# Attention and expert kernel on one core: the causal mask moves from TensorE matmuls into VectorE's row-minimum pass, and the exponential reads SBUF

## The chip, the cores and the metric

One core of a Trainium2 chip runs the whole program. The metric is the device time of one execution in microseconds (us); the kernel before was timed three times: 696.82, 697.52 and 697.78 us, median 697.52.

## The reference

Input x has 2 batches of 1024 tokens of width 128. The tokens are layer-normalised (xn); from xn come a causal attention with 16 heads of width 64 and a mixture of 64 experts (top 3, at most 64 tokens an expert). Note that in the scores the row index is k and the softmax runs over q:

```python
scores = jnp.einsum('bach,baCh->bacC', k, q)
masked = jnp.where(causal, scores, jnp.float32(-MASK_VAL))
attn = jax.nn.softmax(masked / np.float32(np.sqrt(D_HEAD)), axis=-1)
z = jnp.einsum('bacC,baCh->bach', attn, v)
out = jnp.einsum('aeh,bach->bce', W_O, z)
...
x = x + s * g        # s: attention of xn, g: silu of the expert output of xn
```

## The kernel before, in words

The heads go in 8 pairs. A pair is one call of body(p, kind) on every engine: kind "first" for pair 0, "second" for pair 1, "mid" (a hardware loop) for pairs 2 to 6, "last" for pair 7, and "end" for what is left over. A pair has 32 steps (ITEMS). Step t is one item: batch b, row tile i of 128 rows (0 to 7) and head h, in the order b, i, h; its score tile is 128 x 128(i+1), so the causal triangle is left out but for the diagonal block.

What an item passes through:

- scores (lines 585 to 601, TensorE): two fp16 matmuls for each 512 columns (L597, L598) into one of two PSUM tiles ps_s, then one bf16 matmul (L600) of an identity with a 128x128 triangular mask, accumulated on the diagonal block. The scores are scaled by -1/8, and the mask adds +1.25e9, so that a row *minimum* is wanted. Before the matmuls TensorE waits for the exponential of item t-2, which frees the PSUM tile (L590).
- minima (L1023 to L1027, VectorE): a tensor_reduce of the PSUM tile to row_min.
- exponentials (L757 to L768, ScalarE): exp(row_min - x) from PSUM into probs, an SBUF tile with four slots, with the row sum as accumulator output. It waits for the minimum and for the transposes of item t-4, which free the slot.
- transposes (L603 to L614, TensorE): at step t+2 the blocks of probs are transposed against ident into ps_t, in chunks of up to four. VectorE copies out the first chunk of items with i of 4 or more (first_chunk, L1041), ScalarE the last chunk of each item (L785).

Beside these every step has "misc" uses from a table written by hand (MIDDLE, FIRST, FINAL): projections of q, k and v for the next half (L554, L558), probabilities times v (L661), the output projection (L669), the transposed reciprocals (L640), and for the experts the token transpose (tok, L676), first layer (up, L680), transposed hidden layer (hidT, L686) and second layer (down, L693). They share two PSUM tiles ps_m; VectorE and ScalarE empty them. Each engine runs in the order of the program: on TensorE scores(s), transposes(s-2), uses of s; on VectorE minima(s), first_chunk(s-2), reciprocals, uses of s; on ScalarE exponentials(s), chunk(s-2), uses of s.

In pair 0 VectorE also routes the tokens: pieces of route() hang behind steps 0 to 14 (ROUTING), and at step 14 "slots" gives to_slot (L981). Then GpSimd scatters xn into slots_dram with 48 indirect DMAs (L521), SyncE loads the first tokens and weights for the experts (load_up, L364 to L368), and TensorE needs them for ("tok", 0) at step 8 of pair 1 (L676). Pairs 1 to 6 have five expert units each and the last pair two, of which the last "down" is at step 11 of pair 7. When all results are stored (L482), GpSimd gathers them with 48 indirect DMAs (L526 to L532), VectorE sums and finishes (L997 to L1017), and SyncE stores.

GpSimd makes the constants at the start: ident, ident_b, mask, earlier, ones_b, iota_e (L497 to L510), and signals consts.

Of the kernel before, what the change touches and what calls it, by code (L numbers as in the profile page):

```python
# [43 lines left out]
BF16 = mybir.dt.bfloat16  # L44
U32 = mybir.dt.uint32
ALU = mybir.AluOpType
ACT = mybir.ActivationFunctionType
AX_X = mybir.AxisListType.X

P = 128  # L50
B, S, D = 2, 1024, 128
# [4 lines left out]
E, CAP, HID, K = 64, 64, 512, 3  # L56
HB = HID // P
EPS = 1e-5
MASKED = 1e10 / 8
SCALE = -1.0 / 8  # L60
GRP = 4
W4 = GRP * P
# [11 lines left out]
def row_tile(t):  # L74

    return t // (2 * ROWS), (t % (2 * ROWS)) // 2, t % 2
# [83 lines left out]
def build(nc, x, wq, wk, wv, wo, gate_w, gate_b, w1, b1, w2, b2, out):  # L160
# [6 lines left out]
    with ExitStack() as ctx:  # L167
        def sb(name, shape, dt=F32):
            return ctx.enter_context(nc.sbuf_tensor(name, shape, dt))
# [4 lines left out]
        def sem(name):  # L174
            return ctx.enter_context(nc.semaphore(name))
# [5 lines left out]

        ident = sb("ident", [P, P])
        ident_b = sb("ident_b", [P, P], BF16)
        mask = sb("mask", [P, P], BF16)
        earlier = sb("earlier", [P, P], BF16)
        ones_b = sb("ones_b", [P, P], BF16)
        iota_e = sb("iota_e", [P, E])

        xn = sb("xn", [P, TILES, D])  # L190
        xT_hl = sb("xT_hl", [P, 2, B * S], F16)
# [38 lines left out]
        gate_sum = sb("gate_sum", [P, TILES, 1])  # L230
        to_slot = sb("to_slot", [P, TILES * K], U32)
        from_slot = sb("from_slot", [P, TILES * K], U32)

        hid_flat = hid[:, :, :].rearrange("p a b -> p (a b)")
        hot = w1_sb[:, :, :, :].rearrange("p a b c -> p (a b c)").rearrange("p (t k e) -> p t k e", t=TILES, k=K)
# [49 lines left out]
        stacked = [sem(f"stacked{b}") for b in range(B)]  # L285
        hi_ready = sem("hi_ready")
        scores_ready = sem("scores_ready")
        min_ready = sem("min_ready")
        exp_ready = sem("exp_ready")
        rec_made = sem("rec_made")  # L290
# [200 lines left out]
        @block.gpsimd  # L491
        def _(pool):
            def link(n, ins):
                ins.then_inc(pool_chain, 1)
                pool.wait_ge(pool_chain, n)

            pool.memset(ident[:, :], 0.0)  # L497
            pool.memset(ident_b[:, :], 0.0)
            pool.memset(mask[:, :], MASKED)
            pool.memset(earlier[:, :], 1.0)  # L500
            pool.memset(ones_b[:, :], 1.0)
            link(1, pool.memset(iota_e[:, :], 0.0))
            diagonal = dict(compare_op=ALU.not_equal, fill=1.0, base=0, pattern=[[-1, P]], channel_multiplier=1)
            above = dict(compare_op=ALU.is_gt, fill=0.0, base=0, pattern=[[1, P]], channel_multiplier=-1)
            pool.affine_select(out=ident[:, :], in_=ident[:, :], **diagonal)
            pool.affine_select(out=ident_b[:, :], in_=ident_b[:, :], **diagonal)
            pool.affine_select(out=mask[:, :], in_=mask[:, :], **above)
            pool.affine_select(out=earlier[:, :], in_=earlier[:, :], **above)
            pool.iota(iota_e[:, :], pattern=[[1, E]], base=0, channel_multiplier=0,
                      allow_small_or_imprecise_dtypes=True).then_inc(consts, 1)  # L510
            pool.memset(zeros, 0.0).then_inc(zero_set, 1)

            pool.wait_ge(xn_ready, TILES)
            pool.memset(s_acc[:, :, :], 0.0).then_inc(acc_zero, 1)

            pool.wait_ge(zero_filled, 64)
            pool.wait_ge(routed, 1)
            for t in range(TILES):
                for k in range(K):
                    n = t * K + k  # L520
                    pool.indirect_dma_start(slots, bass.IndirectOffsetOnAxis(ap=to_slot[:, n:n + 1], axis=0),  # L521
                                            xn[:, t, :], None, bounds_check=E * CAP - 1,
                                            oob_is_err=False).then_inc(scattered, 16)

            for e in range(MID_FFN):
                pool.wait_ge(y_stored[e], 16 * (PAIRS - 2 + (e < LAST_FFN)))  # L526
            for t in range(TILES):
                for k in range(K):
                    n = t * K + k
                    pool.indirect_dma_start(gathered[t // GRP][:, t % GRP, k, :], None, results,  # L530
                                            bass.IndirectOffsetOnAxis(ap=from_slot[:, n:n + 1], axis=0),
                                            bounds_check=E * CAP - 1, oob_is_err=False).then_inc(got[t // GRP], 16)  # L532
# [3 lines left out]
        def _(pe):  # L536
# [45 lines left out]
            def body(p, kind):  # L582
                steps = PLAN[kind][0]

                def scores(t):
                    b, i, h = row_tile(t)
                    if t % (ITEMS // 2) == 0:
                        pe.wait_ge(stacked[b], 192 * (p + 1))
                    if kind != "first" or t >= 2:
                        pe.wait_ge(exp_ready, p * ITEMS + t - 1)  # L590
                    rows = slice(P * i, P * i + P)
                    n = P * (i + 1)
                    for c in range(0, n, W4):
                        cols = slice(c, min(c + W4, n))
                        o = ps_s[t % 2][:, cols]
                        has_diagonal = cols.stop == n
                        pe.matmul(o, k_hh[b][:, h, rows], q_hl[b][:, h, cols], start=True, stop=False)  # L597
                        last = pe.matmul(o, k_ll[b][:, h, rows], q_hl[b][:, h, cols], start=False,  # L598
                                         stop=not has_diagonal)
                    last = pe.matmul(ps_s[t % 2][:, P * i:n], ident_b[:, :], mask[:, :], start=False, stop=True)  # L600
                    last.then_inc(scores_ready, 1)

                def transposes(p, t):  # L603
# [107 lines left out]
        def _(act):  # L711
# [42 lines left out]
            def body(p, kind):  # L754
                steps = PLAN[kind][0]

                def exponentials(t):  # L757
                    b, i, h = row_tile(t)
                    n = P * (i + 1)
                    act.wait_ge(min_ready, p * ITEMS + t + 1)  # L760
                    if t >= SLOTS:
                        act.wait_ge(t_ready, p * CHUNKS + CHUNK[t - SLOTS, row_tile(t - SLOTS)[1] // GRP] + 1)
                    elif kind != "first":
                        u = ITEMS + t - SLOTS
                        act.wait_ge(t_ready, (p - 1) * CHUNKS + CHUNK[u, 1] + 1)
                    act.activation(probs[:, t % SLOTS, 0:n], ps_s[t % 2][:, 0:n], ACT.Exp,  # L766
                                   bias=row_min[:, t % 4:t % 4 + 1], scale=-1.0,
                                   accum_out=row_sum[:, b, i, h, :]).then_inc(exp_ready, 1)  # L768

# [97 lines left out]
        def _(dve):  # L867
# [46 lines left out]
                                      ALU.subtract).then_inc(xT_low, 1)  # L914

            statistics(0)
            normalise(0)
            low_weights(0)
# [100 lines left out]
            def body(p, kind):  # L1020
                steps = PLAN[kind][0]

                def minima(t):  # L1023
                    b, i, h = row_tile(t)
                    dve.wait_ge(scores_ready, p * ITEMS + t + 1)
                    dve.tensor_reduce(row_min[:, t % 4:t % 4 + 1], ps_s[t % 2][:, 0:P * (i + 1)], AX_X,  # L1026
                                      ALU.min).then_inc(min_ready, 1)  # L1027

                def first_chunk(p, t):

# [113 lines left out]
```

## Time and profile before

| | us |
|---|---|
| three timed runs, median (lowest, highest) | 697.52 (696.82, 697.78) |
| span of the profiled execution | 696.7 |
| TensorE busy | 630.2 (90%) |
| VectorE busy | 443.5 (64%) |
| ScalarE busy | 435.8 (63%) |
| GpSimd busy | 100.1 (14%) |
| chain that ended last, by engine | PE 69%, POOL 12%, DVE 8%, issue 6%, DMA 2%, ACT 2% |

The profiled execution has no time of its own beside its span, 696.7 us; the median is 0.8 us above it. In the profile PE is TensorE's matmuls, PEld its weight loads, DVE is VectorE, ACT ScalarE, POOL GpSimd, SP SyncE. Times of one instruction overlap with those of the next on its engine, matmuls above all, so that what a matmul costs is read from start to start, in the chain. The chain goes back from the last instruction to what released it at each step.

### The profile page before, as it was taken

How to read it: one execution, taken by the hardware profiler on the slowest of the kernel's cores; microseconds unless marked ns; L12 is line 12 of the kernel's file. 1: busy time of each engine (PE TensorE's matmuls, PEld its weight loads, DVE VectorE, ACT ScalarE, POOL GpSimd, SP SyncE). 2: the span in 40 equal slices, each digit the busy share in tenths (PEclk: the TensorE clock that was granted, in tenths of full speed). 3: DMA queues.
4: the chain of work that ended last, by engine and by line, in shares of the span. 5: the costliest groups of instructions: out<-in, count | busy, mean ns of one | idle time of the engine just before them, and what ended most of it. 6: DMA issues, size and time to landing. Idle time of an engine off the chain costs nothing.

```text
span 696.7 us, 15188 instructions
## 1 busy us (share of the span) xinstructions
PE 630.2 (90%) x4888; PEld 407.9 (59%) x4888; DVE 443.5 (64%) x834; ACT 435.8 (63%) x1032; POOL 100.1 (14%) x113
## 2 busy tenths in 40 slices
PE   3688998299999999999999999999999999998980
PEld 1555565155667756666667756666667756575540
DVE  7589574165756758475756758475756758466783
ACT  3365664256587656866587656866587756877540
POOL 2001777200000000000000000000000000017773
PEclk9699999589999999999999999999999999999995
DMA  3604140545650577145750477145750477126223
GB/s 98 205 1 99 38 119 16 149 102 172 169 177 18 129 217 212 60 115 149 191 174 18 125 231 197 57 121 145 191 172 21 124 230 189 45 82 180 52 54 83
DMA packets 66068, 85.82 MB, mean 123 GB/s; under 512 B 10280, under 2 KB 31164, under 8 KB 66032
## 3 DMA queue, kind: packets, MB, share of 16 engines
q1 hardware_dynamic: 62960, 80.84, 42.3%
q0 software_dynamic: 3072, 4.52, 2.6%
q8 instruction: 20, 0.33, 0.2%
q14 instruction: 16, 0.13, 0.1%
HBM read 53.54 MB, written 8.39 MB: 89 GB/s over the span
## 4 chain that ended last, share of the span: by engine, by line
PE 69%; POOL 12%; DVE 8%; issue 6%; DMA 2%; ACT 2%; POOLq 1%; SPq 0%; DVEq 0%; ACTq 0%
PE ps_t L612 14%; PE ps_m L661 14%; PE ps_s L597 8%; PE ps_s L598 7%; POOL slots_dram L521 6%; PE ps_m L680 5%; PE ps_m L693 5%; PE ps_m L554 4%; POOL w_sb L530 4%; PE ps_m L669 3%; PE ps_m L686 3%; PE ps_m L558 2%; POOL b_sb L530 2%; DVE row_min L1026 2%; PE ps_s L600 2%
## 5 line engine op out<-in xcount | busy, mean ns | idle before, releaser
L766 ACT ACTIVATE probs<-ps_s,row_min 128x128 f32<-128x128 f32 (+7 forms) x256 | 190.0, 742 | 221.0 <-DVE row_min L1026 218.7
L1026 DVE TENSOR_REDUCE row_min<-ps_s 128x1 f32<-128x128 f32 (+7 forms) x256 | 190.9, 754 | 58.8 <-PE ps_s L600 55.4
L612 PE MATMUL ps_t<-ident,probs 128*128 128x128 f32 x1152 | 177.9, 279 | 8.6 <-DVE probsT L1041 5.7
L612 PEld LDWEIGHTS ps_t<-ident,probs 128*128 128x128 f32 x1152 | 124.5, 142 | 32.0 <-issue 8.8
L597 PE MATMUL ps_s<-q_hl,k_hh 128*128 128x512 f16 (+3 forms) x384 | 127.7, 333 | 13.0 <-ACT probs L766 8.7
L661 PE MATMUL ps_m<-probsT,v_sb 128*64 128x512 f32 (+3 forms) x768 | 130.9, 490 | 0.3 <-ACT probsT L785 0.3
L598 PE MATMUL ps_s<-q_hl,k_ll 128*128 128x512 f16 (+3 forms) x384 | 121.8, 330 | 0.0
L785 ACT ACTIVATE probsT<-ps_t 128x128 f32<-128x128 f32 (+3 forms) x256 | 110.8, 433 | 2.6 <-PE ps_t L612 1.8
L530 POOL DMA_INDIRECT w_sb<-results_dram,from_slot x36 | 36.2, 1004 | 507.6 <-DMA results_dram<-y_sb 496.9
L661 PEld LDWEIGHTS ps_m<-probsT,v_sb 128*64 128x64 f32 x768 | 52.8, 137 | 77.6 <-issue 68.1
L1041 DVE COPY probsT<-ps_t 128x512 f32<-128x512 f32 x128 | 87.4, 683 | 6.2 <-PE ps_t L612 6.0
L901 DVE SCALAR_TENSOR_TENSOR parts<-ps_m,parts 128x512 f16<-128x512 f32 x64 | 42.1, 687 | 58.1 <-ACT parts L733 58.1
L597 PEld LDWEIGHTS ps_s<-q_hl,k_hh 128*128 128x128 f16 x384 | 38.3, 100 | 64.0 <-issue 24.0
L1070 DVE TENSOR_TENSOR z_sb<-ps_m,rec_rows 128x512 f32<-128x512 f32 x32 | 22.0, 689 | 64.4 <-PE ps_m L661 64.3
L600 PE MATMUL ps_s<-mask,ident_b 128*128 128x128 bf16 x256 | 56.8, 222 | 0.0
L521 POOL DMA_INDIRECT slots_dram<-xn,to_slot x48 | 46.8, 976 | 62.0 <-issue 62.0
L554 PE MATMUL ps_m<-xT_hl,w_hl 128*128 128x512 f16 x192 | 50.9, 395 | 2.1 <-DVE parts L901 1.3
L766 ACT ACTIVATION_READ_ACCUMULATOR probs<-ps_s,row_min 128x1 f32 x256 | 50.8, 198 | 0.0
L598 PEld LDWEIGHTS ps_s<-q_hl,k_ll 128*128 128x128 f16 x384 | 38.1, 99 | 20.8 <-issue 1.1
L733 ACT ACTIVATE parts<-ps_m 128x512 f16<-128x512 f32 x64 | 36.2, 604 | 4.8 <-PE ps_m L554 4.6
L669 PE MATMUL ps_m<-w_o,z_sb 128*128 128x128 f32 x256 | 34.4, 279 | 2.3 <-issue 2.3
L669 PEld LDWEIGHTS ps_m<-w_o,z_sb 128*128 128x128 f32 x256 | 30.9, 192 | 7.4 <-DVE tokT L1083 4.9
(94 smaller groups left out, 585.2 us busy)
## 6 DMA issues: line engine op xcount, KB each, us to landing
w_sb<-w_in SPq DMA_DIRECT2D x32, 512.0 KB, 3.7
w_sb<-w_in SPq DMA_DIRECT2D x64, 256.0 KB, 2.9
q_hl<-parts SPq DMA_DIRECT2D x64, 128.0 KB
k_hh<-parts SPq DMA_DIRECT2D x64, 128.0 KB
k_ll<-parts SPq DMA_DIRECT2D x64, 128.0 KB
b_sb<-b_in SPq DMA_DIRECT2D x64, 128.0 KB, 3.7
slots_dram<-w_sb SPq DMA_DIRECT2D x4, 512.0 KB, 4.1
tok<-slots_dram SPq DMA_DIRECT2D x32, 64.0 KB, 2.0
```

The source lines that it names most:

```text
L521: pool.indirect_dma_start(slots, bass.IndirectOffsetOnAxis(ap=to_slot[:, n:n + 1], axis=0), xn[:, t, :], None, bounds_check=E * CAP - 1, o ...
L530: pool.indirect_dma_start(gathered[t // GRP][:, t % GRP, k, :], None, results, bass.IndirectOffsetOnAxis(ap=from_slot[:, n:n + 1], axis=0) ...
L554: last = pe.matmul(ps_m[bank][:, :], w, x[:, at:at + W4], start=(m == 0), stop=(m == 2))
L597: pe.matmul(o, k_hh[b][:, h, rows], q_hl[b][:, h, cols], start=True, stop=False)
L598: last = pe.matmul(o, k_ll[b][:, h, rows], q_hl[b][:, h, cols], start=False, stop=not has_diagonal)
L612: last = pe.transpose(ps_t[n % 2][:, P * (j % GRP):P * (j % GRP) + P], probs[:, t % SLOTS, P * j:P * j + P], ident[:, :])
L661: last = pe.matmul(o[DH * h:DH * h + DH, off:W4], v_sb[b][:, j, DH * h:DH * h + DH], probsT[g][:, h, j, off:W4], start=(j == 0), stop=(j = ...
L669: last = pe.matmul(o[:, P * i:P * i + P], z_sb[:, g, P * i:P * i + P], w_o[:, :], start=True, stop=True)
L766: act.activation(probs[:, t % SLOTS, 0:n], ps_s[t % 2][:, 0:n], ACT.Exp, bias=row_min[:, t % 4:t % 4 + 1], scale=-1.0, accum_out=row_sum[: ...
L785: act.activation(probsT[g][:, h, GRP * g:i + 1, P * (i % GRP):P * (i % GRP) + P], ps_t[n % 2][:, 0:P * m].rearrange("p (a b) -> p a b", b= ...
L1026: dve.tensor_reduce(row_min[:, t % 4:t % 4 + 1], ps_s[t % 2][:, 0:P * (i + 1)], AX_X, ALU.min).then_inc(min_ready, 1)
L1041: dve.tensor_copy(probsT[1][:, h, 0:GRP, P * (i % GRP):P * (i % GRP) + P], ps_t[n % 2][:, :].rearrange("p (a b) -> p a b", b=P)).then_inc( ...
```

## The change

The mask becomes a row as wide as a score tile, mask_row (128 x 1024, bf16), zero but for the triangle in its last 128 columns. VectorE adds it to the scores in the same instruction that takes the minimum (tensor_tensor_reduce), and writes the masked scores, fp32, into the slot of probs; ScalarE takes the exponential there in place. TensorE no longer has the mask matmul, and its scores wait for the minimum of item t-2 (min_ready) instead of its exponential. The wait for a free slot of probs moves from ScalarE to VectorE, in the mid pairs with one increment of a new semaphore by VectorE ahead of each pass. VectorE waits once for the constants ahead of its first instruction; earlier, ones_b and iota_e now lie in the memory of b2_sb; ident_b is gone.

```diff
-        ident_b = sb("ident_b", [P, P], BF16)
-        mask = sb("mask", [P, P], BF16)
-        earlier = sb("earlier", [P, P], BF16)
-        ones_b = sb("ones_b", [P, P], BF16)
-        iota_e = sb("iota_e", [P, E])
+        mask_row = sb("mask_row", [P, S], BF16)
+        mask = mask_row[:, S - P:S]
...
+        b2_flat = b2_sb[:, :, :].rearrange("p a b -> p (a b)")
+        earlier = b2_flat[:, 0:64].bitcast(BF16)
+        ones_b = b2_flat[:, 64:128].bitcast(BF16)
+        iota_e = b2_flat[:, 128:128 + E]
...
-            pool.memset(ident_b[:, :], 0.0)
+            pool.memset(mask_row[:, 0:S - P], 0.0)
...
-            pool.affine_select(out=ident_b[:, :], in_=ident_b[:, :], **diagonal)
...
                     if kind != "first" or t >= 2:
-                        pe.wait_ge(exp_ready, p * ITEMS + t - 1)
+                        pe.wait_ge(min_ready, p * ITEMS + t - 1)
...
-                        last = pe.matmul(o, k_ll[b][:, h, rows], q_hl[b][:, h, cols], start=False,
-                                         stop=not has_diagonal)
-                    last = pe.matmul(ps_s[t % 2][:, P * i:n], ident_b[:, :], mask[:, :], start=False, stop=True)
+                        last = pe.matmul(o, k_ll[b][:, h, rows], q_hl[b][:, h, cols], start=False, stop=True)
                     last.then_inc(scores_ready, 1)
...
                     act.wait_ge(min_ready, p * ITEMS + t + 1)
-                    if t >= SLOTS:
-                        act.wait_ge(t_ready, p * CHUNKS + CHUNK[t - SLOTS, row_tile(t - SLOTS)[1] // GRP] + 1)
-                    elif kind != "first":
-                        u = ITEMS + t - SLOTS
-                        act.wait_ge(t_ready, (p - 1) * CHUNKS + CHUNK[u, 1] + 1)
-                    act.activation(probs[:, t % SLOTS, 0:n], ps_s[t % 2][:, 0:n], ACT.Exp,
+                    act.activation(probs[:, t % SLOTS, 0:n], probs[:, t % SLOTS, 0:n], ACT.Exp,
...
+            dve.wait_ge(consts, 1)
             statistics(0)
...
                     dve.wait_ge(scores_ready, p * ITEMS + t + 1)
-                    dve.tensor_reduce(row_min[:, t % 4:t % 4 + 1], ps_s[t % 2][:, 0:P * (i + 1)], AX_X,
-                                      ALU.min).then_inc(min_ready, 1)
+                    if t >= SLOTS:
+                        dve.wait_ge(t_ready, p * CHUNKS + CHUNK[t - SLOTS, row_tile(t - SLOTS)[1] // GRP] + 1)
+                    elif kind != "first":
+                        dve.wait_ge(t_ready, (p - 1) * CHUNKS + CHUNK[ITEMS + t - SLOTS, 1] + 1)
+                    if kind == "mid":
+                        dve.sem_inc(may_mask, 1)
+                    dve.tensor_tensor_reduce(out=probs[:, t % SLOTS, 0:n], in0=ps_s[t % 2][:, 0:n],
+                                             in1=mask_row[:, S - n:S], scale=1.0, scalar=LARGEST, op0=ALU.add,
+                                             op1=ALU.min, accum_out=row_min[:, t % 4:t % 4 + 1]
+                                             ).then_inc(min_ready, 1)
```

## Rows read from the trace of the kernel before

**Rows 1.** The page: busy time by engine.
```profile
PE 630.2 (90%) x4888; PEld 407.9 (59%) x4888; DVE 443.5 (64%) x834; ACT 435.8 (63%) x1032; POOL 100.1 (14%) x113
```

**Rows 2.** Chain of waits from 125 to 136 us: start us, us, what.
```profile
126.62 2.14 DMA slots_dram<-xn,to_slot
...
132.45 5.87 DMA b_sb<-b_in
```

**Rows 3.** Chain of waits from 620 to 626 us.
```profile
621.73 0.30 DVE y_sb L1094
```

**Rows 4.** Busy time (x instructions): PE, PEld, DVE, ACT, POOL; granted clock, DMA share, GB/s.
```profile
0.00:134.80 134.80, 94.84 (x759) 61.79 (x760) 85.63 (x216) 66.97 (x165) 51.77 (x65) 0.90 0.31 84
134.80:621.70 486.90, 483.68 (x3761) 313.25 (x3762) 308.30 (x515) 334.67 (x790) 0.00 (x0) 0.99 0.51 139
621.70:696.70 75.00, 51.68 (x369) 32.83 (x367) 49.57 (x103) 34.13 (x77) 48.30 (x48) 0.91 0.36 94
...
26.20:65.40 39.20, 29.43 (x301) 19.70 (x302) 36.29 (x97) 19.82 (x52) 0.00 (x0) 0.86 0.29 81
66.40:128.80 62.40, 50.81 (x371) 31.93 (x367) 33.54 (x56) 36.25 (x94) 46.84 (x48) 0.95 0.19 51
```

**Rows 5.** The same stretches, the mask matmul L600 alone: PE, PEld, clock, DMA.
```profile
0.00:134.80 134.80, 9.38 (x41) 4.22 (x41) 0.90 0.31 84
134.80:621.70 486.90, 43.05 (x195) 19.21 (x195) 0.99 0.51 139
```

**Rows 6.** Chain of waits from 331 to 358 us, one item with i = 6.
```profile
345.14 0.16 PE ps_s L598
345.30 0.06 PE ps_s L600
345.35 0.66 PE ps_t L612 x6
```

**Rows 7.** Groups by shape: xcount, busy us, mean ns, idle before and releaser.
```profile
L1026 DVE TENSOR_REDUCE row_min<-ps_s 128x1 f32<-128x1024 f32 x32 | 39.1, 1223 | 14.5 <-PE ps_s L600 14.5
L1026 DVE TENSOR_REDUCE row_min<-ps_s 128x1 f32<-128x128 f32 x32 | 9.2, 286 | 5.3 <-PE ps_s L600 3.8
L931 DVE TENSOR_TENSOR hid<-ps_s,gate_b_sb 128x1024 f32<-128x1024 f32 x1 | 1.2, 1225 | 6.1 <-PE ps_s L577 6.1
L1094 DVE TENSOR_TENSOR y_sb<-ps_m,b_sb 128x128 f32<-128x128 f32 x32 | 8.8, 287 | 5.5 <-PE ps_m L693 5.0
L946 DVE MATCH_VALUE_LOAD b_sb<-b_sb,hid 128x8 f32 x16 | 1.1, 72 | 0.0
L766 ACT ACTIVATION_READ_ACCUMULATOR probs<-ps_s,row_min 128x1 f32 x256 | 50.8, 198 | 0.0
L821 ACT ACTIVATE rec_rows<-ps_m 128x512 f32<-128x512 f32 x32 | 19.1, 597 | 0.0
L851 ACT ACTIVATE hid<-hid 128x512 f32<-128x512 f32 x32 | 17.4, 617 | 0.1
```

**Rows 8.** The waits between 134.8 and 621.7 us: total us, times, longest.
```profile
PEld ps_s L597 <- ACT probs L766: 5.7, 11, 0.8
...
PE ps_t L612 <- DVE probsT L1041: 1.3, 1, 1.3
```

**Rows 9.** Busy time as in rows 4, over eight items with i of 4 to 7.
```profile
331.50:352.70 21.20, 21.20 (x164) 13.75 (x163) 17.22 (x25) 12.13 (x26) 0.00 (x0) 1.00 0.77 200
```

**Rows 10.** Timeline from 0 to 6 us, POOL, and the first DVE instruction.
```profile
0.95 0.20 POOL L498 MEMSET ident_b<- 128x128 bf16 x1
...
2.16 0.28 POOL L506 TENSOR_SCALAR_AFFINE_SELECT ident_b<-ident_b 128x128 bf16<-128x128 bf16 x1
...
2.90 0.17 POOL L509 IOTA iota_e<- 128x64 f32 x1
3.03 0.94 POOL L511 MEMSET w_sb<- 128x1024 f32 x1
...
3.87 1.29 DVE L881 BATCH_NORM_STATS2 b_sb<-s_acc 128x6 f32<-128x128 f32 x6 [3.87 <-DMA s_acc<-x_in]
```

More of the change, by code:

```diff
@@ L59 @@
 MASKED = 1e10 / 8
+LARGEST = 3e38
 SCALE = -1.0 / 8
@@ L287, in build @@
         scores_ready = sem("scores_ready")
+        may_mask = sem("may_mask")
         min_ready = sem("min_ready")
@@ L595, in scores @@
                         o = ps_s[t % 2][:, cols]
-                        has_diagonal = cols.stop == n
                         pe.matmul(o, k_hh[b][:, h, rows], q_hl[b][:, h, cols], start=True, stop=False)
-                        last = pe.matmul(o, k_ll[b][:, h, rows], q_hl[b][:, h, cols], start=False,
-                                         stop=not has_diagonal)
-                    last = pe.matmul(ps_s[t % 2][:, P * i:n], ident_b[:, :], mask[:, :], start=False, stop=True)
+                        last = pe.matmul(o, k_ll[b][:, h, rows], q_hl[b][:, h, cols], start=False, stop=True)
                     last.then_inc(scores_ready, 1)
@@ L1024, in minima @@
                     b, i, h = row_tile(t)
+                    n = P * (i + 1)
                     dve.wait_ge(scores_ready, p * ITEMS + t + 1)
-                    dve.tensor_reduce(row_min[:, t % 4:t % 4 + 1], ps_s[t % 2][:, 0:P * (i + 1)], AX_X,
-                                      ALU.min).then_inc(min_ready, 1)
+                    if t >= SLOTS:
[8 more added lines that the diff above has]
+                                             ).then_inc(min_ready, 1)
                 def first_chunk(p, t):
```

## The prediction

> **What bounds the kernel now.** I read the busy times first [rows 1]: TensorE is busy for 90% of the span and the next engine for 64%, so the kernel looks bound by TensorE. That is an average over stages, and the change pays only where TensorE's own time is what the end waits for. So I followed the chain of waits for the places where it leaves TensorE, and cut the span there.
>
> There are three stages. Up to 134.8 us the chain does not go through the scores: VectorE routes the tokens (busy for 36.3 of 39.2 us between 26.2 and 65.4), GpSimd then issues 48 scatters (66.4 to 128.8 us) [rows 4], the last lands and SyncE's first loads for the experts follow, 5.9 us for the one that TensorE waits for [rows 2]. TensorE stood still for that load, at step 8 of pair 1. From 134.8 to 621.7 us TensorE is busy for 483.7 of 486.9 us at a granted clock of 0.99, which is the 2.4 GHz level, while VectorE has 308.3 and ScalarE 334.7 [rows 4]. At 621.7 us the last expert result is added [rows 3], and from there GpSimd's 48 gathers (48.3 us of busy time, with gaps for their issue) and the last sums set the end, while TensorE has 51.7 us of work in 75 [rows 4]. Attention work in the first and third stage hides behind GpSimd.
>
> **The change, part by part.** All sums are made against the span of the profiled execution, 696.7 us; the median of the timed runs is 697.5, so 0.8 is added at the end.
>
> *Mask matmuls removed.* All 256 go. 41 of them start before 134.8 us and 20 after 621.7, so 195 are in the stage that TensorE bounds [rows 5]. Their busy time, 43.05 us, is 0.22 each, but matmuls overlap: in the chain the mask matmul starts at 345.30 and the first transpose at 345.35, and the one ahead of it takes 0.16 us for 384 columns, or 0.05 for 128 [rows 6]. The cost lies between 0.05 and 0.06; I take 0.055. 195 x 0.055 = **10.7 us less** (9.8 to 11.7). The 61 others buy nothing: those of the first stage let TensorE reach the wait for the first tokens some 2 us earlier, and it stands there so much longer; those of the last are behind the gathers.
>
> *Scores wait for the minimum.* TensorE's loads for L597 wait for the exponential for 5.7 us in all in the bounded stage, over 11 waits [rows 8]. This wait goes, but it can't give 5.7 us: behind scores(t+2) TensorE's next work is the transposes of item t, which need that same exponential. What is late next is the exponential itself, now hidden by the scores' own matmuls. I take 0, with a gain of 5.7 as the far end.
>
> *Minimum becomes add, minimum and store.* The instruction does not occur before. The rows nearest to it: a reduction of 1024 columns takes 1223 ns and one of 128 takes 286; an addition of two tensors from PSUM, also of 1024 columns, takes 1225, and of 128 takes 287 [rows 7]. A second input and a full output cost nothing on VectorE, so the streaming part stays. New is the minimum as a second output beside the tile. For reading an accumulator the trace has ScalarE's row (198 ns), and for a VectorE instruction that moves no stream MATCH_VALUE_LOAD (72 ns) [rows 7]. I take 72 ns per pass as it is the same engine, between 0 and 198. In the mid pairs an increment of a semaphore comes on top; VectorE's sequencer is ahead of its datapath where this engine is busy, and I cost it at nothing. The Trainium skill ("VectorE: DVE Perf Modes", Two Vector instructions with no wait between them) says that a VectorE operation that writes out its accumulator is two instructions, the main one and an accumulator read; the trace of before shows such a pair on ScalarE only, and with a single instruction instead the term below would be 0.
>
> Where it counts is the routing in pair 0: minima(0) to minima(14) stand ahead of the slots in VectorE's queue. 15 x 0.072 = **1.1 us more** (0 to 3.0), for it delays the scatters one for one, and they delay the restart at 134.8. VectorE's 2.9 us of idle time there can hide part. In the bounded stage it is hidden by VectorE's free time: over the eight densest items VectorE has 17.2 us of work in 21.2 [rows 9]; 8 x 0.072 adds 0.6 and the masks take 0.4 from the stretch. Without that cover TensorE would wait for first_chunk to empty ps_t; such a wait shows once, for 1.3 us [rows 8]. I take 0 for more of them, with 3 us as the other end (a quarter of a microsecond in each of 12 such stretches).
>
> *Exponential from SBUF.* Nearest rows: a ScalarE copy of 512 columns out of PSUM takes 597 ns, a Gelu out of and into SBUF 617 [rows 7]. So 0.02 us an item on an engine that is busy for 334.7 of 486.9 us: nothing. By the Trainium skill ("VectorE: DVE Perf Modes", the section on the TRN2 errata) a ScalarE instruction has a fixed part of 224 cycles from SBUF and 172 from PSUM. That would be an estimate of 43 ns at its 1.2 GHz; the trace shows less than half, and with either the sum stays as it is.
>
> *Waits that move.* VectorE now waits for the last transposes of item t-4 ahead of the pass. TensorE made them at step t-2, before scores(t-1), and the pass waits for scores(t) anyway: never late. Queued behind it are first_chunk and the uses, as before. ScalarE loses the wait. No DMA is moved; SyncE and GpSimd have the same order.
>
> *Start.* VectorE waits for the constants. They are ready at 3.07 us, and the input lets VectorE start at 3.87 [rows 10]. A memset of 1024 columns takes 0.94 us on GpSimd, so one of 896 takes 0.82; 0.20 and 0.28 for ident_b fall away [rows 10]. Ready at 3.4, hidden by the load of x, with 0.4 to spare.
>
> **Sum:** 696.7 - 10.7 + 1.1 = 687.1; with the 0.8 of the median 687.9, say **688.0**. From the bounds of the two terms: 697.5 - 11.7 = 685.8 to 697.5 - 9.8 + 3.0 = 690.7.
>
> **The rivals.**
>
> A. *More is gained:* the 5.7 us of waits for the exponential also go [rows 8]: 688.0 - 5.7 = 682.3. For it: TensorE may work on scores while ScalarE is behind, after the Gelus. Against: the transposes want the same exponential. 7%.
>
> B. *VectorE's longer pass eats part of it:* the minimum costs 0.198 more, as ScalarE's read does, so the routing is 3.0 us later, and 12 dense stretches lose the quarter of a microsecond: 697.5 - 10.7 + 3.0 + 3.0 = 692.8. For it: VectorE is the fullest there, 81% [rows 9], and it empties ps_t. 11%.
>
> C. *Slower: VectorE takes two cycles an element.* The reductions show 1.05 ns for each element, (1223 - 286) / 896 [rows 7]. At twice that, the 15 passes of the routing (8192 columns in all) bring the scatters 8.6 us later. In a stretch like rows 9, eight passes of 6656 columns add 7.0 us and 0.6 for the second output: VectorE then has 24.8 us of work where the stretch took 21.2, and becomes the bound. Some 12 such stretches between 134.8 and 621.7 us cost 3.6 each, 43 us; the 99 masks outside them still give 5.4. 697.5 + 8.6 + 43 - 5.4 = 744. It decides where a pass takes about 0.5 us more than before: below 0.44, which is (21.2 - 0.4 - 17.2) / 8, VectorE isn't the bound. Against it: the two-input additions run at one element a cycle [rows 7]. For it: a reduction carries a value along and an addition stores every element, but no row does both. 8%. 
> D. *The matmuls go but their time stays:* the mask matmul covers the weight load of the first transpose, and that load now stands bare. 10.7 come back: 697.5 + 1.1 = 698.6. Against: the matmul ahead of it, L598, is never shorter than the mask's 128 columns and covers as much. 4%, half of it within what can be told.
>
> **How the numbers follow.** My own sum gets 70%. About 0.2%, or 1.4 us, is what a measurement of this kernel can tell from no change. Faster by more: 70 + 7 + 11 = 88%; within: half of D, 2%; slower: C and the other half of D, 10%. The range takes in my sum's own bounds and B up to 692.8, and on the low side a part of A: 684.5 to 693.0. A's far end, C and D, 19%, are left out.
>
> **What would show it.** Right: no L600; a pass of 1024 columns at about 1.22 us, with a second row of about 0.07 us; the restart at step 8 of pair 1 about 1 us later than 134.8; the stage from there to the last y_sb addition at 476 in place of 486.9 us, TensorE busy throughout; a last stage of 75 us as before; and the waits of L597 for ScalarE gone. Wrong: a pass of over 2 us (C); the restart 3 us later, or waits of L612 for VectorE of some microseconds (B); the middle stage shorter by over 12 us (A) or not at all (D); VectorE starting after 3.9 us because of the constants.

## The result, and the profile after

The changed kernel takes 703.8 us (median of 4 runs, 701.65 to 705.59) against 697.4 before (4 runs, 696.82 to 697.78): ratio 1.0086, 95% interval 1.006 to 1.0112. It is slower by 0.9%; forecast were 688.0 us and a gain. The profiled execution took 705.27 us with a span of 703.4, 6.7 more than before; it lies 1.5 us above the median of its kernel.

The page's busy times and the busy times by stage, cut at the same events as [rows 4] (first token transpose, last y_sb addition, end):

```profile
PE 630.4 (90%) x4632; PEld 398.9 (57%) x4632; DVE 445.5 (63%) x1090; ACT 443.1 (63%) x1032; POOL 100.9 (14%) x112
```
```profile
0.00:134.60 134.60, 96.76 (x719) 60.63 (x720) 86.26 (x257) 67.94 (x165) 52.18 (x64) 0.91 0.30 83
134.60:626.00 491.40, 481.80 (x3566) 305.91 (x3567) 309.44 (x711) 340.55 (x790) 0.00 (x0) 0.99 0.50 137
626.00:703.40 77.40, 51.79 (x349) 32.41 (x347) 49.83 (x123) 34.57 (x77) 48.76 (x48) 0.88 0.35 91
```

TensorE issues 256 matmuls fewer and is "busy" as long as before [rows 1]. The first stage is as long as before, the middle one 491.4 us in place of 486.9, the last 77.4 in place of 75.0. TensorE is busy for all but 9.6 us of the middle stage (3.2 before, rows 4). The row of a matmul is longer than what it costs in a stream (0.22 us against 0.06, rows 6), and as I read it the covered part comes back wherever the stream breaks; so the busy share hides both the gain and the loss.

The operations, grouped by shape (count, busy us, mean ns, idle before), first after, then before where [rows 7] don't have them:

```profile
L1029 DVE CUSTOM_DVE_ANT_0 probs<-ps_s,mask_row 128x1024 f32<-128x1024 f32 x32 | 39.2, 1224 | 17.7 <-PE ps_s L600 17.7
L1029 DVE DVE_READ_ACCUMULATOR2_ANT row_min<- 128x1 f32 x256 | 21.3, 83 | 0.0
L761 ACT ACTIVATE probs<-probs,row_min 128x1024 f32<-128x1024 f32 x32 | 36.8, 1150 | 35.2 <-DVE row_min L1029 35.1
L612 PE MATMUL ps_t<-ident,probs 128*128 128x128 f32 x1152 | 181.8, 279 | 16.1 <-ACT probsT L780 7.1 <-DVE probsT L1046 6.9
L612 PEld LDWEIGHTS ps_t<-ident,probs 128*128 128x128 f32 x1152 | 134.3, 142 | 56.7 <-ACT probsT L780 16.5 <-issue 12.4 <-ACT probs L761 7.7
```
```profile
L766 ACT ACTIVATE probs<-ps_s,row_min 128x1024 f32<-128x1024 f32 x32 | 35.6, 1114 | 33.4 <-DVE row_min L1026 33.3
L612 PE MATMUL ps_t<-ident,probs 128*128 128x128 f32 x1152 | 177.9, 279 | 8.6 <-DVE probsT L1041 5.7 <-ACT probsT L785 1.8 <-issue 0.3
L612 PEld LDWEIGHTS ps_t<-ident,probs 128*128 128x128 f32 x1152 | 124.5, 142 | 32.0 <-issue 8.8 <-ACT probsT L785 7.2 <-ACT probs L766 1.4
```

The new pass is as long as the reduction (1224 and 1223 ns). Its accumulator row of 83 ns overlaps the rest: back to back, the next VectorE instruction starts 1150 ns after a pass of 1024 columns, against 1142 before, and the exponential 1269 against 1260. The exponential itself is 36 ns longer. What grew is the time for which TensorE's transposes stand still until ScalarE has emptied ps_t (probsT, L780): 7.2 to 16.5 us for their loads, 1.8 to 7.1 for the matmuls. The loads also wait longer for the exponential itself (L761, 1.4 to 7.7 us).

One pair, from the first scores of pair 4 to those of pair 5, in the timelines of before and after:

```profile
352.70 0.22 PE L597 MATMUL ps_s<-q_hl,k_hh 128*128 128x128 f16 x1
...
430.98 0.22 PE L597 MATMUL ps_s<-q_hl,k_hh 128*128 128x128 f16 x1
```
```profile
354.95 0.22 PE L599 MATMUL ps_s<-q_hl,k_hh 128*128 128x128 f16 x1
...
433.93 0.22 PE L599 MATMUL ps_s<-q_hl,k_hh 128*128 128x128 f16 x1
```

78.28 us before, 78.98 after. The five middle pairs (2 to 6) run alike: before all five take 78.28, after pair 2 takes 78.77 and the others 78.98 to 79.00. So a pair's length, read at pair 4, repeats to 0.02 us where a whole run varies by several, and it is the measure used below. Together the five cost 3.3 us (394.71 and 391.41). Why, the same item shows in both timelines, before and after:

```profile
364.61 0.33 PE L598 MATMUL ps_s<-q_hl,k_ll 128*128 128x384 f16 x1
...
364.77 0.22 PE L600 MATMUL ps_s<-mask,ident_b 128*128 128x128 bf16 x1
...
365.03 0.56 DVE L1026 TENSOR_REDUCE row_min<-ps_s 128x1 f32<-128x384 f32 x1 [0.17 <-PE ps_s L600]
```
```profile
367.07 0.33 PE L600 MATMUL ps_s<-q_hl,k_ll 128*128 128x384 f16 x1
...
367.67 0.56 DVE L1029 CUSTOM_DVE_ANT_0 probs<-ps_s,mask_row 128x384 f32<-128x384 f32 x1 [0.35 <-PE ps_t L612]
```

I count a matmul's end as its start plus columns over 2.4 GHz, the level at which it ran. Before, the mask ends at 364.82 and the reduction starts 0.20 us later. After, the last scores end at 367.23 and the pass starts **0.44 us** later. Over all items where VectorE was waiting, the median is 0.204 before, and after it is 0.203 in pairs 0, 1 and 7 and 0.443 in the five middle ones. Only the middle pairs are a hardware loop with waits against registers. There the trace has two more sequencer instructions between the scores and the pass: the wait for the scores on a register instruction (L1024) and the increment that carries the wait for the slot (L1028). Before, the pass itself carries the wait for the scores, in the loop too (all 160 passes of the middle pairs), so a wait against a register alone costs nothing.

The profile puts the idle time before the late pass down to transposes (L612). Those that the pass waits for are item t-4's, which TensorE has made ahead of scores(t); the ones shown come behind these scores. Experiment 4 keeps the same wait and starts 0.20 us after the scores, so the transposes aren't the cause.

Who waits for a late pass is seen around step 0 of the same pair, after:

```profile
354.31 1.15 ACT L761 ACTIVATE probs<-probs,row_min 128x1024 f32<-128x1024 f32 x1 [1.36 <-DVE row_min L1029]
...
355.45 0.47 ACT L780 ACTIVATE probsT<-ps_t 128x384 f32<-128x384 f32 x1
...
355.98 0.33 PE L612 MATMUL ps_t<-ident,probs 128*128 128x128 f32 x1 [0.31 <-ACT probsT L780]
```

A late pass makes a late exponential; queued behind that is the copy that empties ps_t, and TensorE waits for the copy. Of the 32 steps of a pair 15 are 0.05 to 0.07 us shorter than before; steps 0, 8, 10, 14, 19, 23, 27 and 30 are 0.11 to 0.26 longer.

The rest of the 6.7 us lies outside these pairs: 1.3 in pair 1, 2.0 at the landing of the last result, 0.5 in the gathers, less 0.4 in the routing and pair 7. The landing, in the chains of waits of before and after:

```profile
621.73 0.30 DVE y_sb L1094
...
622.05 1.53 DMA results_dram<-y_sb
```
```profile
625.97 0.30 DVE y_sb L1099
...
626.29 3.51 DMA results_dram<-y_sb
```

In the twelve kernels of the experiments it took 1.52 to 3.43 us without a pattern by edit; its cause is open. Pair 1's part goes with the clock. Busy times and granted clock (before, then after) from the restart on:

```profile
134.80:143.40 8.60, 7.42 (x31) 4.97 (x32) 3.64 (x6) 2.53 (x6) 0.00 (x0) 0.51 0.60 160
143.40:196.00 52.60, 50.88 (x371) 31.18 (x370) 36.41 (x57) 31.73 (x76) 0.00 (x0) 1.00 0.61 165
```
```profile
134.60:142.30 7.70, 5.99 (x23) 3.67 (x24) 3.03 (x7) 2.30 (x5) 0.00 (x0) 0.50 0.70 194
142.30:149.10 6.80, 4.90 (x32) 3.02 (x30) 5.37 (x9) 3.86 (x11) 0.00 (x0) 1.00 0.17 41
149.10:152.50 3.40, 3.40 (x18) 2.37 (x19) 0.71 (x3) 2.00 (x4) 0.00 (x0) 0.50 0.88 204
```

After standing still until the restart TensorE runs at half clock (1.2 GHz) in both. After, it fell back a second time for 3.4 us, behind a stretch in which it was busy for 4.9 of 6.8 us. The missing clock (the length of a row times one minus its clock) adds to 4.2 us before and 5.5 after; the difference is the 1.3 lost. What decides the second fall wasn't separated from the change: it also shows in the kernel without masks, written out (experiment 9), and not in the changed one, written out (experiment 4).

### The profile page after: what moved, and what is told of

Its sections match the earlier page's. It is cut to its first block, busy times and chain, and to the rows that moved or that the text cites. A ratio compares the mean times of both kernels' runs of the same rounds, so it can differ in the third digit from the quotient of the medians.

```text
span 703.4 us, 15087 instructions
## 1 busy us (share of the span) xinstructions
PE 630.4 (90%) x4632; PEld 398.9 (57%) x4632; DVE 445.5 (63%) x1090; ACT 443.1 (63%) x1032; POOL 100.9 (14%) x112
## 4 chain that ended last, share of the span: by engine, by line
PE 59%; POOL 12%; issue 10%; DVE 5%; ACT 5%; DMA 2%; POOLq 1%; SPq 0%; ACTq 0%; DVEq 0%
PE ps_m L661 14%; PE ps_t L612 12%; PE ps_s L599 7%; PE ps_s L600 6%; POOL slots_dram L524 6%; PE ps_m L693 5%; PE ps_m L680 4%; POOL w_sb L533 4%; PE ps_m L669 3%; PE ps_m L686 3%; PE ps_m L557 2%; ACT probs L761 2%; PE ps_m L561 2%; POOL b_sb L533 2%; DVE probs L1029 2%
## 5 line engine op out<-in xcount | busy, mean ns | idle before, releaser
L761 ACT ACTIVATE probs<-probs,row_min 128x128 f32<-128x128 f32 (+7 forms) x256 | 198.0, 773 | 217.4 <-DVE row_min L1029 216.3
L1029 DVE CUSTOM_DVE_ANT_0 probs<-ps_s,mask_row 128x128 f32<-128x128 f32 (+7 forms) x256 | 191.7, 755 | 69.0 <-PE ps_s L600 54.2
L612 PE MATMUL ps_t<-ident,probs 128*128 128x128 f32 x1152 | 181.8, 279 | 16.1 <-ACT probsT L780 7.1
L612 PEld LDWEIGHTS ps_t<-ident,probs 128*128 128x128 f32 x1152 | 134.3, 142 | 56.7 <-ACT probsT L780 16.5
L600 PE MATMUL ps_s<-q_hl,k_ll 128*128 128x512 f16 (+3 forms) x384 | 122.1, 331 | 0.0
L780 ACT ACTIVATE probsT<-ps_t 128x128 f32<-128x128 f32 (+3 forms) x256 | 107.3, 419 | 1.9 <-PE ps_t L612 1.8
L600 PEld LDWEIGHTS ps_s<-q_hl,k_ll 128*128 128x128 f16 x384 | 38.2, 99 | 21.2 <-issue 1.4
L761 ACT ACTIVATION_READ_ACCUMULATOR probs<-probs,row_min 128x1 f32 x256 | 48.3, 189 | 0.0
L669 PE MATMUL ps_m<-w_o,z_sb 128*128 128x128 f32 x256 | 35.9, 286 | 4.9 <-issue 4.9
L693 PE MATMUL ps_m<-w_sb,hidT 128*64 128x128 f32 x512 | 33.7, 278 | 1.0 <-DVE parts L896 0.7
```

Source lines behind the costliest of these rows:

```text
L612: last = pe.transpose(ps_t[n % 2][:, P * (j % GRP):P * (j % GRP) + P], probs[:, t % SLOTS, P * j:P * j + P], ident[:, :])
L669: last = pe.matmul(o[:, P * i:P * i + P], z_sb[:, g, P * i:P * i + P], w_o[:, :], start=True, stop=True)
L693: last = pe.matmul(o[64 * i:64 * i + 64, 0:D], hidT[:, own % 2, j, 64 * i:64 * i + 64], w2_sb[:, e, i, j, :], start=(j == 0), stop=(j == H ...
L761: act.activation(probs[:, t % SLOTS, 0:n], probs[:, t % SLOTS, 0:n], ACT.Exp, bias=row_min[:, t % 4:t % 4 + 1], scale=-1.0, accum_out=row_ ...
L780: act.activation(probsT[g][:, h, GRP * g:i + 1, P * (i % GRP):P * (i % GRP) + P], ps_t[n % 2][:, 0:P * m].rearrange("p (a b) -> p a b", b= ...
L1029: dve.tensor_tensor_reduce(out=probs[:, t % SLOTS, 0:n], in0=ps_s[t % 2][:, 0:n], in1=mask_row[:, S - n:S], scale=1.0, scalar=LARGEST, op0 ...
```

## The experiments

Each ratio is to the kernel before in the same series (median 697.9 for the first four, 698.1 for the next four, 698.4 and 698.8 for the last). "Middle pair" is measured as above, "late start" as the 0.20 and 0.44 above. In the expectations e1 to e8 are experiments 1 to 8.

**1. The kernel before without its mask matmuls.** The diagonal blocks stay unmasked.

```diff
-                    last = pe.matmul(ps_s[t % 2][:, P * i:n], ident_b[:, :], mask[:, :], start=False, stop=True)
```

> The kernel before with the 256 mask matmuls left out and nothing else changed (so the diagonal blocks are not masked). Theory 1, TensorE is the bound of the middle stage and the 195 matmuls there cost 0.055 us each: 10.7 us less, about 687 us. Theory 2, in about half of the steps TensorE waits for an exponential or for a PSUM tile to be emptied, whatever its busy time shows, so that only the other half gives 0.055 each: 4 to 7 us less, 691 to 693 us.

Measured: 691.76 us, ratio 0.9918 (0.989 to 0.9945); middle pair 425.24 - 348.26 = 76.98, so 1.30 shorter:

```profile
348.26 0.22 PE L596 MATMUL ps_s<-q_hl,k_hh 128*128 128x128 f16 x1
...
425.24 0.22 PE L596 MATMUL ps_s<-q_hl,k_hh 128*128 128x128 f16 x1
```

In pairs 3 to 5, in the loop as well as written out (experiment 9 against 5), 23 of the 32 steps give back 0.05 to 0.07 us each; the other nine give 0.04 or less or take up to 0.07. As I read it, those are steps in which TensorE waits for ScalarE or VectorE. The masks were worth 6.2 us (3.8 to 7.7 by the interval), not 10.7.

**2. The kernel before, with only the late pass.** Masks, tensor_reduce and the exponential from PSUM stay; VectorE gets the second wait and the increment.

```diff
                     dve.wait_ge(scores_ready, p * ITEMS + t + 1)
+                    if t >= SLOTS:
+                        dve.wait_ge(t_ready, p * CHUNKS + CHUNK[t - SLOTS, row_tile(t - SLOTS)[1] // GRP] + 1)
...
+                    if kind == "mid":
+                        dve.sem_inc(may_mask, 1)
                     dve.tensor_reduce(
```

> The kernel before with the waits of the changed kernel ahead of the row minimum (scores, then the transposes of item t-4, in the middle pairs an increment of a new semaphore), mask matmuls, tensor_reduce and exponential from PSUM kept. Theory 1, the wait order makes the pass start 0.44 us behind its last matmul instead of 0.20 in the five middle pairs, and exponential, emptying of ps_t and transposes come late with it: some 2 us for each of these pairs, 10 us in all, about 707 us. Theory 2, the late start hides behind TensorE's other work: 697 to 699 us.

Measured: 702.9 us, 1.007 (1.0053 to 1.0087); late start 0.402; middle pair 79.30, 1.02 longer. These few instructions alone turn the kernel before into one about as slow as after. The price is half of the 2 us a pair that the first theory had; why it is 1.02 here and 1.68 in experiment 4, no run tells.

**3. The changed kernel with the wait for the slot ahead of the wait for the scores.**

```diff
-                    dve.wait_ge(scores_ready, p * ITEMS + t + 1)
...
+                    dve.wait_ge(scores_ready, p * ITEMS + t + 1)
                     if kind == "mid":
```

> The changed kernel with the wait for the transposes of item t-4 put ahead of the wait for the scores; the increment stays behind both. Theory 1, late start of the pass: one instruction less stands between the scores and the pass, start at about 0.35 us instead of 0.44, 2 to 4 us less than the changed kernel, about 699 to 701 us. Theory 2, the late start costs nothing: as the changed kernel, 702 to 705 us.

Measured: 700.99 us, 1.0031 (1.0016 to 1.0046); late start 0.355; middle pair 78.29. Over a third of the delay goes, and 0.69 us of each pair with it. In the pairs outside the loop, with constants, this order is the worse one: 0.312 against 0.203. The trace tells why. Sequencer instructions of the changed kernel, then of this one (shortest, median and longest ns, first and last start):

```profile
L1024 DVEq ALU_OP  x135: 40/40/40, 209.5 to 589.8; - x135
L1024 DVEq EVENT_SEMAPHORE  x84: 21/21/1036, 38.4 to 667.1; - x84
L1028 DVEq EVENT_SEMAPHORE  x160: 21/21/21, 197.6 to 589.9; - x160
```
```profile
L1026 DVEq EVENT_SEMAPHORE  x94: 21/21/50, 27.8 to 664.2; - x94
L1028 DVEq EVENT_SEMAPHORE  x160: 21/21/21, 196.5 to 585.5; - x160
```

A pass carries one wait itself; the second becomes an instruction ahead of it. With constants it is the wait written second: in the changed kernel the slot's (L1024), long satisfied, while the pass carries the scores', 0.203. Here it is the scores' (L1026), so one instruction stands between the scores and the pass, 0.312. In the loop here the increment (L1028) carries the scores' wait: one instruction, 0.355. In the changed kernel's loop there are two, L1024 with the scores' wait and L1028: 0.443.

**4. The changed kernel with the five middle pairs written out**, so that every wait is against a constant and the increment goes. No run separates the two; the carrier of the scores' wait (experiment 3) accounts for both.

```diff
-            with eng.Fori(FIRST_MID, LAST) as p:
+            for p in range(FIRST_MID, LAST):
...
-                    if kind == "mid":
-                        dve.sem_inc(may_mask, 1)
```

> The changed kernel with the loop over the five middle pairs written out, so that all waits are on constants, and without the increment. Theory 1, late start of the pass: the pass starts 0.20 us behind its last matmul in all pairs, each middle pair takes about 77 us in place of 79.0: 693 to 696 us. Theory 2, the late start costs nothing and ScalarE's slower exponential or the new order of the engines does: each middle pair stays at 78.6 to 79.0 us, 701 to 704 us.

Measured: 694.74 us, 0.9957 (0.9941 to 0.9973), faster than both kernels; middle pair 77.30, 1.68 shorter than in the loop. The item shown above now starts 361.73 - (361.37 + 0.16) = 0.20 after its scores:

```profile
361.37 0.33 PE L599 MATMUL ps_s<-q_hl,k_ll 128*128 128x384 f16 x1
...
361.73 0.56 DVE L1026 CUSTOM_DVE_ANT_0 probs<-ps_s,mask_row 128x384 f32<-128x384 f32 x1
```

**5. The kernel before written out in the same way**, the control for 4.

> The kernel before with the loop over the five middle pairs written out and nothing else changed: the control for e4. Theory 1, e4's gain over the changed kernel came from the pass starting on time: the kernel before has no late pass, so nothing changes here, 78.3 us a middle pair, 697 to 698.5 us. Theory 2, writing the loop out is itself worth something (no branches, no register arithmetic): 1 us a pair, 692 to 694 us.

Measured: 700.04 us, 1.0025 (1.0012 to 1.0038); middle pair 78.33. Both theories missed the whole: it is 2.0 us slower, outside the middle pairs, whose sum is the same (391.64 and 391.41). Writing out gives the middle pairs nothing where no start is late, so the gain of 4 is the late start's.

**6. As 4, but the masked scores go back to PSUM**, the exponential reads them there, the scores of t+2 wait for it, and ScalarE has the wait for the slot again.

```diff
-                    dve.tensor_tensor_reduce(out=probs[:, t % SLOTS, 0:n], in0=ps_s[t % 2][:, 0:n],
+                    dve.tensor_tensor_reduce(out=ps_s[t % 2][:, 0:n], in0=ps_s[t % 2][:, 0:n],
...
-                    act.activation(probs[:, t % SLOTS, 0:n], probs[:, t % SLOTS, 0:n], ACT.Exp,
+                    act.activation(probs[:, t % SLOTS, 0:n], ps_s[t % 2][:, 0:n], ACT.Exp,
...
-pe.wait_ge(min_ready, p * ITEMS + t - 1)
+pe.wait_ge(exp_ready, p * ITEMS + t - 1)
```

> Loop written out; VectorE adds the mask and takes the minimum as in the changed kernel, but writes the masked scores back into the PSUM tile, so that ScalarE reads PSUM as before, scores wait for the exponential as before, and ScalarE has the wait for the slot again. Against e1 (no mask at all, 77.0 us a middle pair) it has the accumulator read on VectorE and no more. Theory 1, what is left between e4 and e1 (77.3 to 77.0 us a pair) is ScalarE's slower exponential from SBUF: 77.0 to 77.1 us a pair, 691 to 693 us. Theory 2, it is VectorE's two-output pass: 77.3 us a pair or more, 694 us or more. A write to PSUM that is slower than one to SBUF would show in the duration of the pass.

Measured: 695.91 us, 0.9975 (0.9962 to 0.9988); middle pair 77.41. The exponential takes 1114 ns again (1024 columns), but starts 1325 ns after the start of the pass in place of 1268 in experiment 4: with PSUM as its output the pass gives its minimum later. So this run doesn't tell the exponential's 36 ns from the pass; it says that SBUF is the better place, by 0.11 us a middle pair.

**7. As 4, but the scores wait for the exponential again.**

```diff
-pe.wait_ge(min_ready, p * ITEMS + t - 1)
+pe.wait_ge(exp_ready, p * ITEMS + t - 1)
```

> e4 with the scores waiting for the exponential of item t-2 again instead of its minimum. If the earlier scores are worth something, this is slower than e4 by up to 5 us (the waits for the exponential in the trace of before). If the transposes behind them need the same exponential anyway, it is the same, 694 to 695.5 us, each middle pair within 0.2 us of 77.3.

Measured: 696.11 us, 0.9981 (0.9971 to 0.9992); middle pair 77.30, as in 4. The relaxed wait is worth nothing in the middle pairs. The median is 1.4 us above that of 4 while the profiled executions differ by 0.3; where that lies is open.

**8. As 4, with ScalarE's chunk ahead of its exponential.**

```diff
-                    if kind != "end":
-                        exponentials(s)
...
+                    if kind != "end":
+                        exponentials(s)
```

> e4 with ScalarE emptying the transposes of item t-2 ahead of the exponential of item t instead of behind it. Theory 1, what holds TensorE in the steps that don't get shorter is the emptying of ps_t, queued on ScalarE behind an exponential that waits for the minimum: those steps get shorter, 76.6 to 77.0 us a middle pair, 690 to 693 us. Theory 2, the exponential is late next, since it now waits for transposes that TensorE makes after the scores: as e4 or slower, 695 to 705 us.

Measured: 695.39 us, 0.9964 (0.9951 to 0.9977); middle pair 77.56. Against 4, steps 0, 8 and 10 win 0.31, 0.31 and 0.20 us, steps 1, 5 and 19 lose 0.37, 0.53 and 0.37. As I read it, the exponential is wanted as early as the copy, so neither order frees both.

**9. Experiment 1 written out.**

> The kernel before without its mask matmuls (the diagonal blocks are not masked), with the five middle pairs written out. The kernel before lost 1.9 us in the profiles by being written out and its middle pairs did not change. If writing out costs that and nothing else, this one takes about 693.5 us with middle pairs of 77.0; the kernel after, written out (694.7, pairs of 77.3), is then about 1 us longer by its new pass and its exponential from SBUF. If writing out in itself makes middle pairs shorter where TensorE has slack, it has pairs of 76.7 or less, and the new pass costs more than 0.3 us a pair.

Measured: 693.08 us, 0.9931 (0.9905 to 0.9957); middle pair 76.99. Against 4, the new pass with the exponential from SBUF and the other waits costs 0.31 us a middle pair; the medians differ by 1.7 us, with intervals that overlap.

**10. The changed kernel with the increment doubled** in the middle pairs.

```diff
                     if kind == "mid":
                         dve.sem_inc(may_mask, 1)
+                        dve.sem_inc(may_mask, 1)
```

> The kernel after with the increment of may_mask doubled, in the five middle pairs alone; nothing else differs. If each sequencer instruction between the scores and the pass costs its own time (two of them cost 0.24 us in the kernel after), the pass starts some 0.05 to 0.12 us later still, at 0.49 to 0.56 us after the end of its last matmul, and a middle pair becomes 0.4 to 1.0 us longer than 78.98: 706 to 709 us in all. If an increment without a wait is free and only the waits against a register cost, the latency stays at 0.44, a middle pair at 78.98 and the time at 703.8.

Measured: 734.2 us, 1.0532 (1.0494 to 1.0571): neither theory foresaw that size. The late start is 0.536 (items from the fifth of a pair on), 0.09 later for one instruction more, and eight steps are 0.07 to 0.09 us longer each: that much as the first theory had it. That is 3.7 of the 30.4 us that the five pairs grew by. The other 26.7 stand in one place, steps 1 and 2 of pairs 3 to 6, behind each jump of the loop. In the chain of waits (DVEq is VectorE's sequencer):

```profile
360.57 5.21 issue
365.77 0.06 DVEq L336
365.84 0.05 issue
365.89 0.06 DVEq L1026
365.94 0.05 issue
365.99 0.02 DVEq L1028
366.01 0.07 issue
366.09 0.02 DVEq L1029
366.11 0.13 issue
366.23 0.12 DVE probs L1030
```

L336 is the loop. VectorE jumped back to its top at 359.66, and the sequencer's next instruction comes at 365.77, 6.1 us later; before and after it takes 0.3. Below it the prices can be read off: each sequencer instruction (L1028, L1029) is 0.10 us behind the one ahead of it.

**11. The second increment behind the pass**, as much code in the loop but nothing more ahead of the pass.

```diff
                                              ).then_inc(min_ready, 1)
+                    if kind == "mid":
+                        dve.sem_inc(may_mask, 1)
```

> The kernel after with the second increment of the five middle pairs placed behind the pass instead of ahead of it: as many instructions in VectorE's loop as with two ahead. If the 6.1 us that VectorE loses at the jump back to the top of its loop, once a pair, come from the length of the loop's code, they are there again: about 731 us, pairs of some 85.6. The 0.09 us by which two increments ahead delay each pass should be gone: the start of the pass is back at 0.44 us, and steps 7, 11, 14, 19, 23, 26, 29 and 31 take what they take in the kernel after. If the 6 us come from two increments in a row ahead of a pass, they are gone too, and the time is 703 to 706 us.

Measured: 724.9 us, 1.0377 (1.0347 to 1.0407). The late start is 0.443 again, and steps 3 to 31 and 0 take what they take in the changed kernel, to 0.01 us. The stall at the jump is there, 3.9 to 5.7 us (4.0 to 6.1 in experiment 10):

```profile
356.30 0.06 DVEq L336
...
357.20 4.18 issue
361.38 0.06 DVEq L336
```

Two costs are told apart: place ahead of the pass, and length of the loop.

**12. The second increment ahead of the pass in every other item.**

```diff
+                    if kind == "mid" and t % 2:
+                        dve.sem_inc(may_mask, 1)
```

> The kernel after with the second increment ahead of the pass in every other item only, 16 more instructions in VectorE's loop instead of 32. If the cost of the length sets in at a limit, the jump takes either 0.28 us (as in the kernel after; then about 705 us) or about 6 us (about 731 us). If it grows with the length, the jump takes some 3 us: about 717 us.

Measured: 734.9 us, 1.052 (1.049 to 1.0551); the jump takes 5.3 to 6.0 us, though only 16 instructions were added. So it is a limit, not a slope.

## Why the prediction was wrong, point by point

- **The step that failed:** "In the mid pairs an increment of a semaphore comes on top; VectorE's sequencer is ahead of its datapath where this engine is busy, and I cost it at nothing." It is ahead only where VectorE has work queued. Where the pass waits for the scores, every instruction between that wait and the pass comes on top in full, in the chain that ends with TensorE waiting for ps_t. The increment took over the slot's wait, and the scores' wait left the pass for an instruction ahead of it. "Waits that move: never late" was right about the event and wrong about the price: a wait that is long satisfied still has to be issued, and costs where it stands behind the wait that ends last. Price: 0.24 us for each pass that waits for its scores, 1.68 us a middle pair (experiment 4), 8.2 for the five (394.71 - 386.50), in the direction of slower. Experiment 2 shows the same in the kernel before, 1.02 a pair.
- **Masks removed, 10.7 us:** mis-sized, 6.2 (experiment 1). The 0.055 us each are right; that TensorE bounds every step of the middle stage is not. I took the 99% busy share of [rows 4] for that.
- **The new pass:** 72 ns for the accumulator was mis-sized. The row is 83 ns, and the next instruction starts 8 ns later for it. The routing came out 0.3 us later (first scatter 66.43 to 66.69), not 1.1, and the restart was no later at all (134.8 to 134.6). The Trainium skill ("VectorE: DVE Perf Modes", Two Vector instructions with no wait between them) has such an operation as two instructions; the trace agrees, with its second row of 83 ns.
- **Exponential from SBUF, nothing:** 36 ns in place of 20, on an engine with free time on average but not in this chain. With the pass it makes 0.31 us a pair (experiments 4 and 9). By the Trainium skill ("VectorE: DVE Perf Modes", the section on the TRN2 errata) it is 224 cycles against 172, an estimate of 43 ns; the trace's 36 is nearer to that than to my 20.
- **Scores wait for the minimum, 0:** held in the middle pairs (experiment 7, 77.30 with either wait). TensorE's waits for the exponential at this line are gone, as forecast, but waits for the minimum came in their place, 20.3 us over 25 waits in the middle stage against 5.7 over 11.
- **Start hidden, two cycles an element (C), matmuls go but their time stays (D):** no sign of any; the pass is 1224 ns, and experiment 1 gives the masks' time back.
- **B** had the right kind of place (ps_t is emptied late) with the wrong cause and size, and still ended faster.

The books of a middle pair: 78.28 - 1.30 (masks) + 0.32 (pass, exponential, order) + 1.68 (late start) = 78.98. The terms are differences of four measured pairs (before, experiments 1 and 4, after), so the sum closes by construction; what it tells is the size of each. Five times the forecast of -1.76 was -8.8 and the measured sum is +3.3: 12.1 of the 16.3 us between my sum of 687.1 and the span of 703.4. The other 4.2 are the masks and the clock in pair 1 (3.1 with pair 7) and the last stage (2.4), less 1.3 for the first stage.

Open: the landing of the last result (2.0 us), and whether the second fall of the clock in pair 1 belongs to the change.

## What to carry to other kernels

A wait that has long been satisfied isn't free when it stands between the event that comes last and the instruction that this event releases: count the sequencer instructions there, look which instruction carries the wait that ends last, and measure with the loop written out. A busy share of 99% doesn't say that an engine bounds every step; look at which steps show it waiting for others, and value removed work only in the rest. Before putting instructions into a long hardware loop, count what is in it, for the cost may come in one jump.

## What was not expected of the hardware

- **A loop that is too long stalls at its jump.** Counted in the trace from jump to jump, VectorE's loop has 171 instructions before, 267 after, 283 in experiment 12 and 299 in 10 and 11. Up to 267 the jump takes 0.30 to 0.36 us; from 283 on 3.9 to 6.1. The changed kernel is 16 instructions or less from losing another 20 to 30 us. Two loops of 299 have different stalls, so length alone doesn't set their size. The Trainium skill ("Runtime: NRT & Kernel Launch", Instruction fetch mechanics) says that an engine holds two blocks of 256 instructions, and that a taken branch to a place outside them has to fetch it. The trace agrees with a long stall only at the jump of the longer loops; that it is a fetch isn't shown, and where the loop lies against the blocks was not tried.
- **Sequencer instructions on VectorE cost 0.09 to 0.10 us each** ahead of a waiting pass: 0.443 to 0.536 us for one increment more, 0.355 to 0.443 for the slot's wait behind the scores'. With constants and the scores' wait on the pass itself the same two waits add nothing (0.203); with the scores' wait on an instruction ahead of the pass they add 0.109 (experiment 3).
- **A pass that writes PSUM gives its accumulator later**: the exponential starts 1325 ns after its start, in place of 1268 with the output in SBUF (1024 columns, experiments 6 and 4). Its accumulator row takes 141 ns in place of 83.
